# The last batch's scatters and the second half's plan, issued among the routed tiles of the first half

### Which function is being tuned?

```python
x = L0_attn_x                       # [32, 512, 256]
x = x + _layernorm(attention(_layernorm(x)))     # 16 heads, 4 key groups, causal
x = x + _layernorm(ffn(_layernorm(x)))

def ffn(x, gate_w, gate_b, shared_*, experts_*):
    router_logits = sigmoid(x @ gate_w + gate_b)          # 16 experts
    expert_values, expert_indices = top_k(router_logits, k=2)
    expert_values = expert_values / sum(expert_values)
    hg = einsum('bsd,edi->bsei', x, experts_wg)
    hu = einsum('bsd,edi->bsei', x, experts_wu)
    all_outputs = einsum('bsei,eid->bsed', silu(hg) * hu, experts_wd)
    selected = take_along_axis(all_outputs, expert_indices[..., None], axis=2)
    expert_weighted = sum(expert_values[..., None] * selected, axis=2)
    return x + mlp(x, shared_wg, shared_wu, shared_wd) + expert_weighted
```

### What does the change do?

Batch 31 is no longer scattered in the attention phase, and the second half's plan is not computed there. VectorE computes that plan in three pieces, behind routed tiles 30, 36 and 42 of the first half. GpSimd issues the eight scatters of batch 31 behind tiles 1, 4, ..., 22, and the 16 pads of the second half behind tiles 54, 57, ..., 99. SyncE stores the second plan after the load for tile 46 and loads it after that for tile 54. The masks for pad rows are computed for each half by itself. The buffers that this needs are allocated outside the attention phase. The bodies of the plan's functions are the same as before.

```diff
+class Plan:
+
+
+    def __init__(self, dve, v):
+        self.dve = dve
+        self.steps = Steps(dve, v["plan_steps"], PLAN_STEPS)
+        (self.counts, self.tile_ends, self.tiles_of, self.jumps, self.spare, self.tiles_i, self.past, self.jumped,
+         self.tile_plan, self.tile_plan_i, self.tile_no, self.pad_base, self.pad_at, self.plan_stored, self.planned) = (
+            v[n] for n in ("counts", "tile_ends", "tiles_of", "jumps", "spare", "tiles_i", "past", "jumped",
+                           "tile_plan", "tile_plan_i", "tile_no", "pad_base", "pad_at", "plan_stored", "planned"))
+
+    def do(self, ins):
...
+        self.steps.did(ins)
+        self.steps.settle()
+
+
+    def ends(self, half):
+
+        self.steps.begin(half)
+        if half:
+            self.dve.wait_ge(self.plan_stored, 16 * half)
+        self.do(self.dve.tensor_scalar(self.tiles_i[:, :], self.counts[:, NT, :], float(P - 1), None, ALU.add))
...
+            src, dst = dst, self.tile_ends if dst is self.jumps else self.jumps
+        self.do(self.dve.tensor_tensor(self.pad_at[:, half, :], self.counts[:, NT, :], self.pad_base[:, :], ALU.add))
+        self.do(self.dve.tensor_tensor(self.spare[:, :], self.tile_ends[:, :], self.tiles_of[:, :], ALU.subtract))
...
+    def tiles(self, half):
+
+        self.do(self.dve.tensor_tensor(self.past[:, :, :], self.tile_no[:, :, :],
+                             self.tile_ends[:, :].unsqueeze(1).to_broadcast([P, TQ, E]), ALU.is_ge))
...
+    def limits(self, half):
+
+        self.do(self.dve.tensor_tensor(self.jumps[:, 0:E - 1], self.spare[:, 1:E], self.spare[:, 0:E - 1], ALU.subtract))
...
+        self.dve.tensor_scalar(self.tile_plan_i[:, 2, :].bitcast(F32), self.tile_plan[:, 2, :], self.spare[:, 0:1], None, ALU.add) \
+            .then_inc(self.planned, 1)
+        self.steps.end()
...
@@ in layer(), before attention_phase (moved there from attention_phase) @@
+        h2 = sb("h2", [P, 2, NT, ROW])
+        slot = [sb(f"slot{k}", [P, NT, 2], U32) for k in range(2)]
+        tile_ends, tiles_of, jumps, spare = (sb(n, [P, E]) for n in ("tile_ends", "tiles_of", "jumps", "spare"))
+        tiles_i = sb("tiles_i", [P, E], I32)
+        past, jumped = sb("past", [P, TQ, E]), sb("jumped", [P, TQ, E])
+        tile_plan = sb("tile_plan", [P, 3, TQ])
+        tile_plan_i = sb("tile_plan_i", [P, 3, TQ], I32)
...
@@ -519,10 +582,9 @@
                     sp.wait_ge(experts_in, 16 * 3 * (E + 1))
                     for half in range(2):
                         sp.dma_start(sorted_dram[half][E * STRIDE:LIST, :], pad_row).then_inc(spare_stored, 16)
-                if c == B // 2 + 1 or c == B + 1:
-                    half = c // B
-                    sp.wait_ge(planned, half + 1)
-                    sp.dma_start(plan_dram[half].rearrange("w (q p) -> p w q", p=P), tile_plan_i[:, :, :],
+                if c == B // 2 + 1:
+                    sp.wait_ge(planned, 1)
+                    sp.dma_start(plan_dram[0].rearrange("w (q p) -> p w q", p=P), tile_plan_i[:, :, :],
                                  allow_slow_non_contiguous=True) \
                         .then_inc(plan_stored, 16)
 
...
@@ -668,7 +730,7 @@
                         split_max(b, arg[0] // 2)
                     if step != "side":
                         continue
-                    if exists(c - 2):
+                    if exists(c - 2) and c - 2 < B - 1:
...
+            plan = Plan(dve, v)
 
             for c in TURNS:
                 for at, step, arg, ahead in TURN:
                     b = c + ahead
                     if step == "side":
-                        if c - 2 in (B // 2 - 1, B - 1):
+                        if c - 2 == B // 2 - 1:
                             if at == SIDE["plan_ends"]:
-                                plan_ends((c - 2) // (B // 2))
+                                plan.ends(0)
                             if at == SIDE["plan_tiles"]:
-                                plan_tiles((c - 2) // (B // 2))
+                                plan.tiles(0)
                             if at == SIDE["plan_limits"]:
-                                plan_limits((c - 2) // (B // 2))
+                                plan.limits(0)
...
+PLAN_AT, PADS_AT = 30, 54
 PLAN_STEPS = 3 + 8 + 3 + 10 + 4
 ROUTE_STEPS = (1 + NT + NT + 1 + 2 + 4 + 2
                + 1 + NT + 2 + 1 + 1)
@@ -1260,10 +1272,13 @@
 
         @block.sync
         def _(sp):
-            sp.wait_ge(v["plan_stored"], 16 * 2)
-            sp.dma_start(plan_row[:, :, :, :], plan_dram[:, 0:2, :].unsqueeze(0)).then_inc(plan_loaded, 16)
-            sp.dma_start(limits[:, :, :], plan_dram[:, 2, :].bitcast(F32).partition_broadcast(P)) \
-                .then_inc(limits_loaded, 16)
+            def load_plan(half):
+                sp.wait_ge(v["plan_stored"], 16 * (half + 1))
+                sp.dma_start(plan_row[:, half, :, :], plan_dram[half, 0:2, :].unsqueeze(0)).then_inc(plan_loaded, 16)
+                sp.dma_start(limits[:, half, :], plan_dram[half, 2, :].bitcast(F32).partition_broadcast(P)) \
+                    .then_inc(limits_loaded, 16)
+
+            load_plan(0)
             sp.wait_ge(plan_loaded, 16)
 
             def load_rows(t):
@@ -1301,6 +1316,15 @@
 
             for t in range(2 * TILES):
                 load_rows(t)
+                if t == PLAN_AT + 16:
+                    sp.wait_ge(v["planned"], 2)
+                    sp.dma_start(plan_dram[1].rearrange("w (q p) -> p w q", p=P), v["tile_plan_i"][:, :, :],
+                                 allow_slow_non_contiguous=True) \
+                        .then_inc(v["plan_stored"], 16)
+                if t == PLAN_AT + 24:
+                    load_plan(1)
+                if t == TILES - 1:
+                    sp.wait_ge(plan_loaded, 16 * 2)
                 if t == 2 * RD:
                     sp.wait_ge(v["h2_stored"], 16 * B)
                 if t >= 2 * RD and t % RD == 0 and t // RD - 2 < NH:
@@ -1326,6 +1350,24 @@
             pool.memset(minus_half[:, :], -0.5).then_inc(numbered, 1)
             pool.wait_ge(numbered, 3)
 
+            def scatter_last(i):
+                if i == 0:
+                    pool.wait_ge(v["slots_ready"], B)
+                    pool.wait_ge(v["h2_copied"], 16 * B)
+                j, k = i // 2, i % 2
+                pool.indirect_dma_start(
+                    out=sorted_dram[1][:, :], in_=v["h2"][:, k, j, :], in_offset=None,
+                    out_offset=bass.IndirectOffsetOnAxis(ap=v["slot"][(B - 1) % 2][:, j, k:k + 1], axis=0),
+                ).then_inc(v["scattered"][(B - 1) % 2], 16)
+
+            def pad_last(e):
+                if e == 0:
+                    pool.wait_ge(v["planned"], 2)
+                pool.indirect_dma_start(
+                    out=sorted_dram[1][:, :], in_=v["pad_row"], in_offset=None,
+                    out_offset=bass.IndirectOffsetOnAxis(ap=v["pad_at"][:, 1, e:e + 1], axis=0),
+                ).then_inc(v["padded"], 16)
+
             for t in range(2 * TILES):
                 k = t % YD
                 pool.wait_ge(named, t + 1)
@@ -1335,11 +1377,10 @@
                     out=y_dram[:, :], in_=ysb[:, k, :], in_offset=None,
                     out_offset=bass.IndirectOffsetOnAxis(ap=to_row[k][:, 0:1].bitcast(U32), axis=0),
                 ).then_inc(y_stored[k], 16)
-                if t < E:
-                    pool.indirect_dma_start(
-                        out=sorted_dram[1][:, :], in_=v["pad_row"], in_offset=None,
-                        out_offset=bass.IndirectOffsetOnAxis(ap=v["pad_at"][:, 1, t:t + 1], axis=0),
-                    ).then_inc(v["padded"], 16)
+                if t % 3 == 1 and t // 3 < 2 * NT:
+                    scatter_last(t // 3)
+                if t >= PADS_AT and (t - PADS_AT) % 3 == 0 and (t - PADS_AT) // 3 < E:
+                    pad_last((t - PADS_AT) // 3)
 
             def add_pair(b):
                 pool.wait_ge(y_loaded[b % NY], 16 * (b // NY + 1))
@@ -1397,6 +1438,8 @@
                 ins.then_inc(turned, 1)
 
             def name_expert(t):
+                if t == TILES:
+                    pe.wait_ge(plan_loaded, 16 * 2)
                 expert[t] = pe.value_load(plan_row[0:1, t // TILES, 0, t % TILES:t % TILES + 1], min_val=0, max_val=E - 1)
 
             def gate_up(t):
@@ -1588,6 +1631,22 @@
                 dve.scalar_tensor_tensor(out=ysb[:, k, :], in0=ps_y[:, t % 2, 0:D], scalar=rows[:, t % RD, D + 1:D + 2],
                                          in1=half_row[:, t % 2, :], op0=ALU.mult, op1=ALU.add).then_inc(y_taken, 1)
 
+            plan = Plan(dve, v)
+
+            def pads_aside(half):
+                dve.wait_ge(limits_loaded, 16 * (half + 1))
+                dve.tensor_scalar(keep[:, half, :], limits[:, half, :], row_no[:, 0:1], -1.0, ALU.is_gt, ALU.mult) \
+                    .then_inc(kept, 1)
+                dve.wait_ge(kept, 3 * half + 1)
```

(92 more changed lines are left out.)

### What does the profiler show before the change?

The page is one execution under the profiler, slowest core; times in us unless marked ns, Lnnn a source line. Parts: engine busy times, 40 slices in busy tenths (PEclk is TensorE's granted clock), DMA queues, the critical chain, the costliest instruction groups (busy, mean ns, idle before and its releaser), DMA issues. The chain is left out here.

```text
span 2608.2 us, 60699 instructions
## 1 busy us (share of the span) xinstructions
PE 2379.2 (91%) x18798; PEld 1572.4 (60%) x18798; DVE 1969.6 (76%) x5205; ACT 1507.6 (58%) x3420; POOL 1648.8 (63%) x2776
## 2 busy tenths in 40 slices
PE   2899999999999999999999999998279999999997
PEld 1456655566555665555665556655158887887664
DVE  2778878788888888788888887875347777776887
ACT  1366666666666766666766667667124444444654
POOL 3455666656666665677656666563366676766887
PEclk7899999999999999999999999999689999999999
DMA  7334434445344454444454444531356556554997
GB/s 215 87 98 145 148 117 123 123 142 154 120 125 123 138 151 125 119 135 131 143 157 122 123 122 139 152 113 60 60 149 190 161 160 202 162 160 152 309 352 243
DMA packets 288653, 388.02 MB, mean 149 GB/s; under 512 B 27922, under 2 KB 238098, under 8 KB 288212
## 3 DMA queue, kind: packets, MB, share of 16 engines
q1 hardware_dynamic: 260788, 308.56, 40.7%
q0 software_dynamic: 27552, 75.57, 8.5%
HBM read 193.40 MB, written 172.27 MB: 140 GB/s over the span
## 5 line engine op out<-in xcount | busy, mean ns | idle before, releaser
L846 ACT ACTIVATE probs<-ps_a 128x512 f32<-128x512 f32 (+1 forms) x1408 | 726.9, 561 | 489.3 <-PE ps_a L731 471.1
L966 DVE TENSOR_REDUCE negmax<-ps_d 128x2 f32<-128x768 f32 (+3 forms) x768 | 787.7, 1039 | 238.8 <-PE ps_d L715 230.9
L713 PE MATMUL ps_d<-ks,qs 96*128 96x128 bf16 (+3 forms) x2048 | 487.6, 304 | 71.3 <-DVE negmax L966 55.2
L729 PE MATMUL ps_a<-qs,ks 99*128 99x512 bf16 (+3 forms) x2048 | 515.5, 305 | 25.0 <-DMA qs<-k_parts_negmax_t 10.8
L731 PE MATMUL ps_a<-mask_exp,ident_bf 128*128 128x128 bf16 x2048 | 396.6, 221 | 0.0
L715 PE MATMUL ps_d<-mask_max,ident_bf 128*128 128x128 bf16 x2048 | 394.2, 221 | 0.0
L1334 POOL DMA_INDIRECT y_dram<-ysb,to_row x286 | 281.5, 984 | 117.2 <-POOL pool_cell L193 107.8
L713 PEld LDWEIGHTS ps_d<-ks,qs 96*128 96x128 bf16 x2048 | 202.2, 99 | 227.8 <-DVE negmax L966 67.7
L743 PE MATMUL ps_out<-probs,va 128*32 128x512 f32 (+3 forms) x4096 | 334.7, 446 | 0.0
L729 PEld LDWEIGHTS ps_a<-qs,ks 99*128 99x128 bf16 x2048 | 201.0, 99 | 190.3 <-issue 40.4
L193 POOL TENSOR_TENSOR pool_cell<-zero_col 1x1 f32<-1x1 f32 x318 | 58.2, 183 | 407.2 <-DVE slot L1068 366.3
(11 more groups left out here) (191 smaller groups left out, 4509.9 us busy)
## 6 DMA issues: line engine op xcount, KB each, us to landing
qs<-q_stack_dram SPq DMA_DIRECT2D x128, 384.0 KB, 7.2
rows<-sorted_dram SPq DMA_DIRECT2D x286, 129.0 KB
y_in<-y_dram SPq DMA_DIRECT2D x32, 1024.0 KB, 7.8
q_stack_dram<-q_parts SPq DMA_DIRECT2D x64, 384.0 KB
x_in<-in_x SPq DMA_DIRECT2D x32, 512.0 KB
q_stack_dram<-q_parts SPq DMA_DIRECT2D x64, 256.0 KB
x<-in_x SPq DMA_DIRECT2D x32, 512.0 KB, 9.9
h_dram<-h SPq DMA_DIRECT2D x32, 512.0 KB, 3.0
```

The costliest lines, as they stand in the source:

```text
L713: pe.matmul(ps_d[:, number % 2, at:at + width], qs[0:KR, b % 2, h, j * P:(j + 1) * P], ks[0:KR, b % 2, g, 0:width], start=True, stop=False)
L729: pe.matmul(ps_a[:, number % 3, at:at + width], ks[0:KM, b % 2, g, j * P:(j + 1) * P], qs[0:KM, b % 2, g * HG + h0 + k, j * P:T], start=Tr ...
L846: act.activation(probs[:, at:at + nh * width], ps_a[:, number % 3, 0:nh * width], ACT.Exp) \
L966: dve.tensor_reduce(negmax[:, g // 2, j, at:at + nh], src, AX_X, ALU.max, negate=True) \
```

### What were the times without the change?

| what | value |
|---|---|
| median of 3 runs | 2611.44 us (2605.58 to 2615.89) |
| profiled execution | 2610.03 us, span 2608.2 us |
| TensorE matmul busy | 2379.2 us, 91% |
| VectorE busy | 1969.6 us, 76% |
| ScalarE busy | 1507.6 us, 58% |
| GpSimd busy | 1648.8 us, 63% |
| output scatters of routed tiles (L1334) | 286, 281.5 us busy, mean 984 ns |
| scatters of routed rows (L656) | 256, 254.7 us busy, mean 995 ns |

### What was expected?

Bounds: at the boundary the chain of routing, scatters, barrier and plan load; in the first tiles GpSimd, later TensorE. Boundary 14 us plus tiles net 5 us gave 19 us off 2611.4: 2592 us, range 2582 to 2604.

### Faster or slower?

New time over old: 0.9939, so faster.

| what | before | after |
|---|---|---|
| median | 2610.61 us (2605.58 to 2615.89, 10 runs) | 2594.46 us (2591.47 to 2598.39, 10 runs) |
| profiled execution, span | 2608.2 us | 2591.7 us |

The ratio of after to before is 0.9939, with a 95% interval of 0.993 to 0.9949: 16 us less. The forecast was 2592 us, range 2582 to 2604.

A forecast was written before the change was run, and what follows sets the result against it.

The forecast's parts named there:

- the boundary: Between attention and routed tiles: taking the eight scatters and second plan off it gains 14 us, from 10.8 up to 18.
- upper bound: Between attention and routed tiles: up to 18 us gained if part of the 13.55 us is the scatters' landing.
- Moving the pads: First routed tiles: 16 pads at one a tile cost 15.7 us, less about 3 us of slack; 13 us back.
- One transfer in three tiles: Routed tiles: 24 transfers, 5.24 us against 4.92 per three tiles, 7.7 us excess, buffers hide perhaps 3; 5 us given.
- The plan on VectorE: Routed tiles: the 5.7 us plan stands between TensorE's feeds in three pieces; 3 us given after slack.
- The allowance for slack: Plan on VectorE among the tiles: each of its three pieces counted less about 0.8 us of slack.
- the tiles as a whole: Routed tiles: 13 us back from the pads, 5 us given to transfers, 3 us to the plan; net 5 us gained.
- the strongest way to the other side: Barrier ends where it did (0 us); scatters, pads, plan stall tiles, also through SyncE's wait, costing 5 and 5 more: 2616 us.

### Why was the prediction right?

The forecast, 19 us less, was close to the 16 us measured. Its mechanism holds in the main: the boundary and the first tiles are what the change shortens. But that the number came out so close is partly luck: the boundary gave 10.7 us more than forecast, and a stop that the forecast had no term for took 10.8 us.

**The main cause: eight scatters left the boundary between the phases.** In the kernel before, GpSimd issued them for 10.8 us behind the slots, and the barrier let the engines through only 13.55 us after the last. In the changed kernel it lets them through 0.3 us after the slots. From the slots to the first tile it is 5.55 us in the place of 30.24. With the scatters alone put back, the kernel took 2609.3 us, ratio 1.0017 to the kernel before against 0.9939 for the whole change, a difference of 20 us by the ratios (15 us by the medians), and the first tile started 24.84 us after the slots.

**The step that was too small: the boundary, 14 us forecast, 24.7 us measured.** The forecast took 10.8 us of issue and 3 us of the 13.55 us behind it. Even its upper bound, 18 us, left 6 us of the wait standing once the scatters were gone. The wait has a part that no transfer explains, but it was seen only right behind GpSimd's indirect DMAs: with the scatters back and the plan's store gone it was 8.84 us, of which 7.7 us passed with no transfer moving; with the last indirect DMA 20 us old the barrier was passed 0.3 us after the slots, and with the plan but no scatters at the boundary 0.4 us after the plan's store had been issued. So the whole 13.55 us left with the scatters. In the kernel before, 7.8 of them were transfers still moving, slowed by the plan's store, and for 5.7 us nothing moved. The profile before had a hint in its DMA shares: a window drawn finely around the idle time shows when the last transfer stops and how long nothing moves.

**Moving the pads: 13 us forecast, 14.6 us measured.** The first 22 tiles took 51.75 us before and 37.16 after (37.2 to 38.5 over all kernels without the pads there). GpSimd at 2.62 us for an output scatter and a pad set the pace there, against TensorE's 1.64 us a tile. With the 16 pads one to a tile at tiles 54 to 69, tiles 54 to 104 took 95.82 us against 83.56 in the kernel before: 12.3 us, so it is the pads and not the start of the phase.

**One transfer in three tiles: 5 us forecast, 5 to 7 us measured.** Three tiles with one extra transfer need 5.24 us of GpSimd against 4.92 us of TensorE. Tiles 54 to 142 lost 5.9 us (7.9 in the second profile of the changed kernel), but not all of it to the pads. 1.2 to 1.4 us go at tiles 69 to 72, where VectorE computes the masks of the second half; the forecast had no term for that. Only 3.1 us stand in tiles 54 to 104, where the pads are, and 2.8 us behind them, in tiles 104 to 142 (65.67 us against 62.89). In a stretch of 70 us from about tile 103 on, VectorE waits 3.5 us for output scatters, against 0.4 us before. With the pads one to a tile, done by tile 69, it waits 1.0 us there, and tiles 104 to 142 took 63.64 us. So over tiles 54 to 142 the dense pads cost only 5 to 7 us more than the sparse ones, which agrees with the medians (5 to 8 us). The eight scatters in tiles 1 to 22 lost nothing: these tiles took 37.16 us with them and 37.94 us without.

**The plan on VectorE: 3 us forecast, 4 to 6 us measured.** Tiles 30 to 45 took 30.83 us against 25.03 before and 26.64 with the plan put back at the boundary. The allowance for slack, 0.8 us for each of three pieces, was too kind. VectorE feeds TensorE with two buffers and takes from it with two. The pieces are 2.5, 2.05 and 1.05 us long, and against the kernel with the plan put back their tiles took 1.9, 1.75 and 0.55 us longer. What made tiles 30 to 36 slower there too (11.69 us against 10.02) is open.

**The step that was missing: the plan's store, 10.8 us.** The forecast had no term for it, and the tiles as a whole, forecast to gain 5 us, lost 10.3 us. The store writes 3 KB as 768 pieces of 4 bytes. Nearly all of them start within one microsecond, but behind them loads of rows and output scatters stood for 8 us, with the DMA engines 63% busy at 46 GB/s and a packet of SyncE's loads taking 0.29 us on average in the place of 0.05, and tile 46 took 10.06 us. Stored in 128 pieces of 24 bytes at the same place, with SyncE waiting for the plan as long as before (3.0 us), the stop was gone (tiles 45 to 49: 7.12 us against 17.61) and the kernel took 2586.17 us beside 2591.82. "DMA: Bandwidth & Descriptors" in the Trainium skill says, in "Why a DMA increments its semaphore by 16 and not by 1", that one descriptor moves one contiguous run, and names under "Specifications" 512 B as the smallest transfer at line rate. The traces agree that the short runs are dear, but here the transfers behind them pay. Both 4 and 24 bytes are far under that size, and the step from one to the other already took the stop away. With the bytes equal, the number of pieces (768 to 128) and their size changed together; no run tells which of the two decides.

**So the strongest way to the other side half came true.** It named a stall of the tiles through SyncE's wait for the plan. The stall came at that very place, but by the store's pieces and not by the wait, and the barrier's gain was large enough to carry it. The plan's move by itself was worth nothing: with it back at the boundary the ratio was 0.9941, the same as the whole change. There the store held up the plan's load (6.33 us in the place of 2.00), and the first tile came 18.01 us after the slots.

What stays open: why passing the barrier takes 7.7 us with nothing in flight behind the indirect DMAs, why transfers stay slow for 8 us after the small pieces have started, and how much of the removed stop reaches the end (5.7 us by the medians, up to 11 us in the profiles).

### What carries over to other kernels?

At a barrier between phases, ask how old each engine's last DMA will be; work that is not needed until later is best taken from just in front of it, and among other work it may cost nothing. Look at the pieces of a store and not only at its bytes: 3 KB in 4-byte pieces, moved among loads that a full pipeline needs, stopped everything for 8 us, and a layout with one run for each partition took the stop away. When a helper engine gets extra work, compare its time for a group of steps with the bottleneck's time for the same group: 5.24 against 4.92 us was a small loss over 16 groups, 2.62 against 1.64 us a large one.

### What was not expected of the hardware?

- Passing the barrier took 8.84 us after the last of eight indirect DMAs, of which 7.7 us passed with no transfer moving; when the last indirect DMA was 20 us old it was passed 0.3 us after VectorE's last operation.
- A 3 KB store of 768 four-byte pieces delayed transfers on other queues too. At the boundary the same 384 packets of GpSimd's scatters took 39.3% of the 16 engines with it and 10.5% without it, over 28 us. Among the tiles VectorE waited 7.88 us for an output scatter of GpSimd, and a load of 512 KB took 12.5 us to land, against 5.3 us behind the store in 24-byte pieces.
- VectorE's plan, of 5.7 us, cost the tiles 4 to 6 us although VectorE was idle 22% of the time in a full stretch of tiles (busy 78.09 of 100 us in the kernel before). Its idle time is in pieces of about 0.3 to 0.5 us, which a chain of small dependent operations does not fit.
